# Four layers in one kernel: the next stage's first batch and weights are readied ahead, and the shared expert's first products are moved

## The diff under test

Each stage takes an object for the next one (`following`), allocated ahead on either side of the on-chip memory. In its last batch it loads the next stage's weights and batch 0, normalizes and transposes that batch, and copies it out of the accumulation banks; the next stage begins with it. This holds for layers 0 to 1, 1 to 2 and 2 to 3, and layer 2's attention loads the weights and rows of layer 2's finish and has GpSimd scale the weights. Layer 2's finish now has its loops unrolled and waits for its output banks tile by tile. The projections hold the values in two buffers instead of one. The shared expert's first products leave layer 3's finish: those of batches 2 and 3 run at the end of layer 3's projection, from transposed rows that are still in memory, and those of batches 0 and 1 run in the placing. Their activated results go to DRAM and are loaded by the finish, which now accumulates in four banks in place of two. The waits for the projection's stores move into the placing. The tables of layer 3's attention load in the experts' stage instead of the placing, and there ScalarE writes their constant rows.

The core of the diff:

```diff
+                    following.load_rows(sp, 0)
+                if b == 1:
+                    following.load_weights(sp)
...
+                    elif h == 3:
+                        following.moments(dve, 0)
+                    elif h == 4:
+                        following.fold(dve, 0)
+                    elif h == 5:
+                        following.scaled(dve, 0)
...
                 def turn_next(c):
+                    if b + 1 == NB:
+                        following.turn_first(pe, pT, c)
+                        return
...
+class Spectra:
...
+    def load_weights(self, sp):
+        dft, cor, inv, w1, b1, a1, bl1, cf, ident_d = self.sources
+        sp.dma_start(self.ident[:], ident_d).then_inc(self.ident_in, 16)
+        sp.dma_start(self.A1[:], a1).then_inc(self.lora_in, 16)
+        sp.dma_start(self.BL[:], bl1).then_inc(self.lora_in, 16)
+        sp.dma_start(self.CF[:], cf).then_inc(self.lora_in, 16)
+        sp.dma_start(self.DFT[:], dft).then_inc(self.dft_in, 16)
+        sp.dma_start(self.W[:], w1).then_inc(self.lora_in, 16)
+        sp.dma_start(self.COR[:], cor).then_inc(self.dft_in, 16)
+        sp.dma_start(self.INV[:], inv).then_inc(self.inv_in, 16)
+        sp.dma_start(self.BB[:], b1.partition_broadcast(P)).then_inc(self.bias_in, 16)
+
+    def load_rows(self, sp, b):
+        sp.dma_start(self.X[:], self.x_v[b]).then_inc(self.x_loaded, 16)
+
...
+    def turn_first(self, pe, banks, c):
+        if c == 0:
+            pe.wait_ge(self.ident_in, 16)
+        if c >= 2:
+            pe.wait_ge(self.xt_ready, c - 1)
+        for t in range(NT):
+            if c == 0:
+                pe.wait_ge(self.xf_ready, 2 * (t + 1))
+            ins = pe.transpose(banks[:, c % 2, t * P:(t + 1) * P], self.XF[:, t, c * P:(c + 1) * P], self.ident[:])
+        ins.then_inc(self.xt_psum, 1)
+
+    def features(self, act, banks, b):
+        for c in range(KC):
+            act.wait_ge(self.xt_psum, b * KC + c + 1)
+            act.activation(self.XT[:, c], banks[:, c % 2], ACT.Copy).then_inc(self.xt_ready, 1)
...
-            normed(0)
             folded_dense()
             dve.wait_ge(pads_set, 1)
             for b in range(NB):
                 lags(b)
                 folded_weights(b)
                 if b + 1 < NB:
-                    normed(b + 1)
+                    front.moments(dve, b + 1)
+                    front.fold(dve, b + 1)
+                    front.scaled(dve, b + 1)
+                else:
+                    following.statistics(dve, 0)
+                    following.norm(dve, 0)
...
-            turn(XF, (xf_ready, 0), 2, (xt_ready, 0), xt_psum)
             pe.wait_ge(dft_in, 32)
...
+class Shared:
...
+    ORDER = (2, 3, 0, 1)
+    WITH_ROWS = 2
...
+    def load_rows(self, sp, k):
+        sp.dma_start(self.XT[k % 2][:], self.xt_d[self.ORDER[k]]).then_inc(self.xt_loaded[k % 2], 16)
+
+    def up(self, pe, k, s, xt, bank):
+        if k:
+            pe.wait_ge(self.h_ready, 2 * k + s - 1)
+        for w in range(2):
+            for c in range(KC):
+                at = (w * KC + c) * P
+                ins = pe.matmul(bank[:, w], self.WS[:, s, at:at + P], xt[:, c], start=(c == 0), stop=(c == KC - 1))
+        ins.then_inc(self.h_psum, 1)
+
+    def silu(self, act, k, s, bank):
+        act.wait_ge(self.h_psum, 2 * k + s + 1)
+        if k:
+            act.wait_ge(self.h_ready, 2 * k + s - 1)
+        act.activation(self.A[:, s], bank[:, 0], ACT.Silu, bias=self.WS[:, s, WE - 2:WE - 1]).then_inc(self.act_ready, 1)
+
+    def gated(self, dve, k, s, bank):
+        if k >= 2 and s == 0:
+            dve.wait_ge(self.h_stored[k % 2], 16 * (k // 2))
+        dve.wait_ge(self.act_ready, 2 * k + s + 1)
+        dve.scalar_tensor_tensor(self.H[:, k % 2, s], bank[:, 1], self.WS[:, s, WE - 1:WE], self.A[:, s], ALU.add,
+                                 ALU.mult).then_inc(self.h_ready, 1)
+
+    def store(self, sp, k):
+        sp.wait_ge(self.h_ready, 2 * k + 2)
+        sp.dma_start(self.hs_d[self.ORDER[k]], self.H[:, k % 2]).then_inc(self.h_stored[k % 2], 16)
...
-        V = sb("V", [P, NG, NT, nk, VW])
+        V = [sb(f"V{i}", [P, NG, NT, nk, VW]) for i in range(2)]
...
+            if shared:
+                shared.load_rows(sp, Shared.WITH_ROWS)
+                for k in range(Shared.WITH_ROWS):
+                    shared.store(sp, k)
+            else:
+                stores.wait(sp)
...
+            if shared:
+                pe.wait_ge(shared.ws_in, 16)
+                pe.wait_ge(v_ready, NB * NT - 1)
+                pe.wait_ge(turned, (NB * NT - 1) * 4)
+                shared.up(pe, 0, 0, XT[Shared.ORDER[0] % 2], pA[:, 0])
             for k in range(NC):
                 turn_heads(NB * NT - 1, k)
+            if shared:
+                pe.wait_ge(v_ready, NB * NT)
+                pe.wait_ge(turned, NB * NT * 4)
+                shared.up(pe, 0, 1, XT[Shared.ORDER[0] % 2], pA[:, 1])
+                for k in range(1, Shared.WITH_ROWS):
+                    for at in range(2):
+                        shared.up(pe, k, at, XT[Shared.ORDER[k] % 2], pA[:, at])
             if gate:
                 pe.wait_ge(chit_ready, 1 + NB * NT)
...
+                    for e in range(2):
+                        sp.wait_ge(o_stored[e], 16 * ((n + 1 - e) // 2))
...
+class Finish2:
...
+    def load(self, sp):
+        sp.dma_start(self.ident[:], self.ident_d).then_inc(self.w_in, 16)
+        sp.dma_start(self.BB[:], self.b2.partition_broadcast(P)).then_inc(self.w_in, 16)
+        sp.dma_start(self.SB[:], self.sel_d.partition_broadcast(P)).then_inc(self.w_in, 16)
+        sp.dma_start(self.W[:], self.w2).then_inc(self.w_in, 16)
+        sp.dma_start(self.WO[:], self.wo).then_inc(self.w_in, 16)
+        self.load_rows(sp, 0)
+
+    def load_rows(self, sp, b):
+        sp.dma_start(self.XT[b % 2][:], self.xt_d[b]).then_inc(self.loaded[b % 2], 16)
+        sp.dma_start(self.X[b % 2][:], self.x_v[b]).then_inc(self.loaded[b % 2], 16)
+
+    def prepare(self, pool):
+        pool.wait_ge(self.w_in, 80)
+        for c in range(KC):
+            pool.tensor_tensor(self.W[:, c], self.W[:, c], self.SB[:], ALU.mult).then_inc(self.w_ready, 1)
...
+def finish2(nc, x_out, o_d, front, following):
...
+            load_heads(0)
+            front.load_rows(sp, 1)
+            load_heads(1)
+            following.load_weights(sp)
+            for b in range(2, NB):
+                sp.wait_ge(y_stored[b % 2], 16)
+                front.load_rows(sp, b)
+                load_heads(b)
+                if b == 2:
+                    following.load_rows(sp, 0)
...
-                    pe.wait_ge(y_ready, n * NT + NT)
...
+                    if b:
+                        pe.wait_ge(y_ready, (b - 1) * NT + t + 1)
                     for c in range(KC):
+                        pe.matmul(pO[:, t], XT[b % 2][:, c, t * P:(t + 1) * P], W[:, c], start=(c == 0), stop=False)
+                pe.wait_ge(ot_ready, b * KC + KC)
+                for t in range(NT):
+                    for c in range(KC):
+                        ins = pe.matmul(pO[:, t], OT[:, c, t * P:(t + 1) * P], WO[:, c], start=False,
+                                        stop=(c == KC - 1))
+                    ins.then_inc(out_psum, 1)
+                    if last:
+                        following.turn_first(pe, pT, t)
...
-            def up(b, s):
-                if b:
-                    pe.wait_ge(h_ready, 2 * b + s - 1)
-                for w in range(2):
-                    for c in range(KC):
-                        at = (w * KC + c) * P
-                        ins = pe.matmul(pH[:, s, w], WS[:, s, at:at + P], XT[b % 2][:, c], start=(c == 0),
-                                        stop=(c == KC - 1))
-                ins.then_inc(h_psum, 1)
...
+            for c in range(2):
+                turn_rows(0, c)
             for b in range(NB):
-                pe.wait_ge(xt_loaded[b % 2], 16 * (b // 2 + 1))
-                up(b, 0)
-                pe.wait_ge(o_loaded[b % 2], 16 * (b // 2 + 1))
-                turn_rows(b, 0)
-                turn_rows(b, 1)
-                up(b, 1)
-                turn_rows(b, 2)
-                turn_rows(b, 3)
-                for t in range(NT):
-                    n = b * NT + t
-                    if n >= 2:
-                        pe.wait_ge(y_ready, n - 1)
+                pe.wait_ge(h_loaded[b % 2], 16 * (b // 2 + 1))
+                for t in range(NT):
+                    if b:
+                        pe.wait_ge(y_ready, (b - 1) * NT + t + 1)
+                    for s in range(2):
+                        pe.matmul(pY[:, t], H[b % 2][:, s, t * P:(t + 1) * P], WD[:, s], start=(s == 0), stop=False)
+                    if t == 0:
+                        turn_rows(b, 2)
+                    if t == 1:
+                        turn_rows(b, 3)
+                    if t == 2:
+                        turn_gates(b)
+                for t in range(NT):
```

(108 more changed lines are left out.)

775 lines of the change are left out of this document (415 added, 360 removed).

## What the kernel has to compute

```python
# layer 0: linear attention with 8 selected heads, plus a base product and low-rank experts
# layer 1: autocorrelation by Fourier products, plus x @ W.T and low-rank terms
# layer 2: causal attention, 32 heads of 16, plus where(row and column selected, x @ weight.T + bias, 0)
# layer 3: causal attention, plus 16 routed experts (top 2) and one shared expert:
def step(y, p):
    w1, b1, w2, b2, w3, b3, ge = p
    h = jax.nn.silu(xt @ w1 + b1) * (xt @ w2 + b2)
    return (y + ge[:, None] * (h @ w3 + b3), None)
y, _ = jax.lax.scan(step, jnp.zeros_like(xt), (ew1, eb1, ew2, eb2, ew3, eb3, gate.T))
z = jax.nn.silu(xt @ sw1 + sb1) * (xt @ sw2 + sb2) @ sw3 + sb3     # shared, inner width 256
return (y + z).reshape(shape)
```

## The kernel as it stood

| what | before |
|---|---|
| median of three | 2344.63 us |
| the profiled execution, own time / span | 2347.42 / 2345.6 us |
| TensorE busy, mean granted clock | 2102.6 us (90%), 0.936 |
| TensorE busy in 400 to 440 us (layer 0 to 1) | 9.88 + 7.69 of 40 us, clock 0.88 and 0.61 |
| in 620 to 660 us (layer 1 to 2) | 10.55 + 5.49 of 40 us, clock 0.75 and 0.56 |
| in 740 to 800 us (layer 2's projection to attention) | 12.69 + 14.20 + 3.33 of 60 us |
| in 1160 to 1200 us (to layer 2's finish) | 8.13 + 5.79 of 40 us, clock 0.82 and 0.50 |
| in 1320 to 1340 us (layer 2 to 3) | 3.80 of 20 us, clock 0.58 |
| in 1540 to 1620 us (the placing) | 0.70 + 8.76 + 12.48 + 9.98 of 80 us, clock 0.50 to 0.59 |
| in 2180 to 2340 us (layer 3's finish) | 160 of 160 us, clock 0.92 and then 1.00 |
| layer 2's projection, TensorE's wait for ScalarE (c_CX, L1353) | 13.1 us, once |

### One profiled run, no edit

One profiled execution on the slowest core, in us unless ns is written; L12 is line 12 of the kernel. 1 busy time (PEld: TensorE's weight loads), 2 busy tenths in 40 slices (PEclk: granted clock), 3 DMA queues, 4 the chain that ended last, 5 costly groups with the idle time before them and its releaser, 6 DMA issues. The chain is left out here.

```text
span 2345.6 us, 30978 instructions
## 1 busy us (share of the span) xinstructions
PE 2102.6 (90%) x10053; PEld 1258.8 (54%) x10054; DVE 1169.9 (50%) x3021; ACT 713.5 (30%) x1199; POOL 331.6 (14%) x483
## 2 busy tenths in 40 slices
PE   7999999599788699999969699936997999999999
PEld 3444444355444377777634344425664777776444
DVE  1436446686665476776400255442335676764132
ACT  1111111254222155555500022201221555555110
POOL 1000100123234000000011022233442000000410
PEclk8999999899889699999979899967997999999999
DMA  6010110311158357666343436378444577676640
GB/s 275 0 54 16 39 36 0 129 54 54 55 173 184 100 98 119 111 123 118 59 171 125 165 100 201 115 253 224 143 145 107 94 133 127 123 131 153 222 145 31
DMA packets 143729, 276.24 MB, mean 118 GB/s; under 512 B 56861, under 2 KB 67237, under 8 KB 130502
## 3 DMA queue, kind: packets, MB, share of 16 engines
q1 hardware_dynamic: 131830, 241.03, 40.1%
q0 software_dynamic: 6560, 21.50, 3.5%
q10 hardware_dynamic: 5248, 12.59, 1.6%
HBM read 187.69 MB, written 83.17 MB: 115 GB/s over the span
## 5 line engine op out<-in xcount | busy, mean ns | idle before, releaser
L1800 ACT ACTIVATE g_PT<-g_pS 128x1024 f32<-128x1024 f32 (+1 forms) x192 | 166.1, 882 | 131.3 <-PE g_pS L1916 129.3
L1800 ACT ACTIVATE d_PT<-d_pS 128x1024 f32<-128x1024 f32 (+1 forms) x192 | 166.0, 882 | 128.9 <-PE d_pS L1916 126.7
L1836 DVE CUSTOM_DVE_ANT_0 g_MS<-g_pX,g_MASK 128x512 f32<-128x512 f32 (+1 forms) x256 | 152.5, 623 | 92.0 <-PE g_pX L1898 86.7
L1836 DVE CUSTOM_DVE_ANT_0 d_MS<-d_pX,d_MASK 128x512 f32<-128x512 f32 (+1 forms) x256 | 152.5, 623 | 91.9 <-PE d_pX L1898 86.5
L1898 PE MATMUL d_pX<-d_KS,d_QS 96*128 96x256 f32 (+3 forms) x512 | 162.6, 384 | 16.0 <-DVEq L1828 13.7
L1611 PE MATMUL f_pA<-f_W,f_XT 128*128 128x512 f32 x384 | 174.0, 595 | 0.8 <-ACT f_XT L1304 0.8
L1898 PE MATMUL g_pX<-g_KS,g_QS 96*128 96x256 f32 (+3 forms) x512 | 162.3, 383 | 12.7 <-DVEq L1828 10.4
L1914 PE MATMUL g_pS<-g_QS,g_KS 104*128 104x256 f32 (+3 forms) x512 | 134.2, 341 | 3.5 <-DMA g_QS<-g_MR 3.2
L1914 PE MATMUL d_pS<-d_QS,d_KS 104*128 104x256 f32 (+3 forms) x512 | 132.2, 337 | 1.0 <-ACT d_PT L1800 0.8
L476 PE MATMUL a_pO<-a_MW,a_SG 128*128 128x512 f32 x256 | 119.3, 604 | 0.0
L451 PE MATMUL a_pQ<-a_XT,a_WQ 128*128 128x512 f32 x256 | 115.6, 594 | 0.0
(11 more groups left out here) (376 smaller groups left out, 3651.0 us busy)
## 6 DMA issues: line engine op xcount, KB each, us to landing
d_QS<-c_q SPq DMA_DIRECT2D x64, 256.0 KB, 4.4
d_KS<-c_k SPq DMA_DIRECT2D x128, 128.0 KB, 5.5
g_QS<-f_q SPq DMA_DIRECT2D x64, 256.0 KB, 4.4
g_KS<-f_k SPq DMA_DIRECT2D x128, 128.0 KB, 5.5
m_W<-in_w SPq DMA_DIRECT2D x12, 1024.0 KB, 13.5
j_ys<-j_Y SPq DMA_DIRECT2D x48, 256.0 KB, 3.2
f_v<-f_V SPq DMA_DIRECT2D x4, 1088.0 KB, 4.6
g_V<-f_v SPq DMA_DIRECT2D x32, 136.0 KB, 2.9
```

The lines of the kernel that those rows point to most:

```text
L1800: act.activation(PT[i % 2][:, heads[0]:heads[-1] + 1, OFF[j]:OFF[j] + N], scores_of(u), ACT.Exp, scale=SCALE).then_inc(exp_ready, 1)
L1836: dve.tensor_tensor_reduce(MS[:, u, 0:N], maxima_of(i * TOPS, u)[:, 0], MASK[:, S - N:S], 1.0, -BIG, ALU.add, ALU.max, MX[:, t, h:h + 1]). ...
```

## Timing with the edit

The kernel now needs 3.7% less time.

| | before | changed |
|---|---|---|
| median of the runs, us | 2344.36 (2343.27 to 2346.94) | 2258.09 (2253.18 to 2265.05) |
| changed / before, 95% interval | | 0.9633 (0.9603 to 0.9662) |
| the profiled execution's own time / its span, us | 2347.42 / 2345.6 | 2265.05 / 2263.3 |
| TensorE's mean granted clock | 0.936 | 0.951 |

The kernel is 86 us faster. The forecast was 108 us, to 2237 us: the time lies 21 us above that and inside the range of 2210 to 2270. The changed kernel was run once more on another chip: 2253.08 us (2250.81 to 2258.19), ratio 0.9619 (0.9600 to 0.9638), span 2251.3.

The account below looks back on a forecast made before the run. The prediction took TensorE, never resting from 2180 us on, as the bound of the end. Its terms, -55 + 13 - 55 - 8 - 3 = -108 us, gave 2237 us, range 2210 to 2270.

Parts of the forecast that it names:

- The last stage: Layer 3's finish at the end: the shared expert's 128 first products, about 55 us of TensorE, all leave it.
- The value buffers: Layer 2's projection: two value buffers remove a 13.1 us wait, closing stores may take part back: -8 us.
- The boundaries: Starts of layers 1, 2, layer 2's finish and layer 3: shorter TensorE waits, -14, -15, -15 and -11, in all -55 us.
- the early release of banks: Layer 2's finish: it releases its banks tile by tile, -3 us.
- The step that failed: Stage tails before boundaries: transposes and VectorE's statistics move there, costing 3 to 4 us in layers 0 and 1.
- The placing: Before the token products: half the moved products enter, and the first expert tile comes about 13 us later: +13 us.
- The rival by which the kernel ends at 2355 us: Placing at half clock (55 us), expert weights behind it, boundaries keeping store waits: about 2355 us; chance of slower 0.02.

## Afterwards

### Why the forecast had the direction and the mechanism, and was 21 us too fast

**The main cause.** The shared expert's first products, 128 records of TensorE, left the last stage, which TensorE bounds: it fell from 162.8 to 107.9 us. Half of them went into 25 us in which TensorE had stood idle for stores and tables. With that move put back, and with it the order of the last stage and the place of its attention's tables, the kernel took 2292.0 us against 2253.1 on the same chip, so it is worth 38.9 us of the 91 gained there (2344.3 to 2253.1). Readying the next stage ahead of each boundary is worth about as much: with it put back the kernel took 2295.8 us, a gain of 51.1 us on the kernel before where the changed one gains 86.3 and 91.2, so 35 to 40 us. A second value buffer in the projections brings 8 us, by the profiles alone.

**The last stage, forecast -55 us.** The step said that all the time of the 128 moved records leaves it. It measured -54.9. The price came from the spacing of records of the same shape elsewhere in the trace, 0.43 us, and TensorE had no idle time there that could have taken it back.

**The value buffers, forecast -8 us.** The step said that layer 2's projection loses a 13.1 us wait of TensorE and that its closing stores take part of it back. The wait vanished and TensorE's gap behind the projection grew by 5.4 us: -8.1 in the kernel whose stages ready themselves as before. In the changed kernel's two profiles the stretch is 6.0 and 11.9 us shorter.

**The boundaries, forecast -55 us, with 3 more for the early release of banks.** The step said that four stages begin 11 to 15 us earlier each, with 6 to 10 us of wait left. Their first TensorE instructions had waited 82.8 us, and now wait 37.2. The starts of layer 1 and of layer 2's projection came together 28.9 us earlier (forecast 29), layer 2's finish gained 16.3 (forecast 18), layer 3's projection 8.3 (forecast 11), since it still loads the router's tables itself and waits 12.3 us for them. That is 53.5 us of 58, counted stage by stage; the whole kernel shows 35 to 40, net of what the next step left out. Part of the wait that is left in layer 2's finish, 9.2 us, isn't a floor: it loads the heads of batch 0 in its own stage (4.8 us to landing), though they were stored long before.

**The step that failed: what the work moved ahead costs the stage that takes it in.** The boundaries term held no price for the early loads but 3 to 4 us in layers 0 and 1, and nothing in layer 2's attention. That stage grew by 12.5 us in one profile and 7.9 in another. 6.4 to 7.4 us of it are the burst: SyncE issued 4.8 MB within 4 us, a 64 KB transfer of row maxima on ScalarE's queue, which the attention's next products need, was used 9.3 us after its issue, TensorE waited 4.6 us, and its clock in that tail was 0.87 instead of 1.00. With the same load split over the attention's last four groups the wait was gone and the tail took 31.25 us, as before the change (31.30), against 38.65. The Trainium skill, "DMA: Bandwidth & Descriptors", section "Queues, rings and completion order", says that each transfer engine takes turns packet by packet between the queues that have work. The trace agrees only so far: a queue of its own didn't keep the small transfer from being late beside the burst. The other 6 us of the first profile can't be put to the change: the attention starts at the granted clock 0.50, the 1.2 GHz level, and stays there about 25 us in one execution of the changed kernel and 40 in another. The kernel before has one profile (24 us); whether the change makes the long form more frequent isn't shown.

**The placing, forecast +13 us.** The step said that the moved products delay the first expert tile by 13 us. It was 15.6 us from the start of layer 3's projection (284.3 against 268.7 us with the move put back), and 4.2 more in the experts (186.65 against 182.5), in all 20. Two parts of the step were off. The token products were taken to stand at half clock whatever the change did; they took 7.8 instead of 13.9 us, because TensorE came to them from the shared products and not from waiting. The Trainium skill, "TensorE: Matmul & The Clock Gate", Part 1, says that sustained work brings TensorE to 2.4 GHz and idleness to 1.2; the granted clock of 0.99 in 1540 to 1560 us agrees, and the clock of 0.50 in two other kernels with the same placing doesn't, where it fell among the token products with TensorE busy just before (5.00 of 5 us in one of them). There they took 10.5 us, and the first expert tile came no later. So the time gained on them bought nothing, because of what the step left out. The last of the moved products' stores is issued behind the expert weights on SyncE, and the barrier waits for it. The next stage began 14.1 to 14.8 us after that store's issue in five profiles. After the placing's last cast it was 8 us in the changed kernel, before 1.0. With these stores on ScalarE's queue it began 10.0 us after the issue and 4.4 us after the cast. The kernel then took 2248.8 instead of 2253.1 us, a difference that the executions don't resolve. The Trainium skill, "DMA: Bandwidth & Descriptors", section "Queues, rings and completion order", gives ScalarE and SyncE queues of their own, between which each transfer engine takes turns. The trace agrees that a queue without the long load helps, 10.0 us instead of 14.4, though 10 us are left. In the experts the second gathered tile comes 6 to 7 us after TensorE is ready for it (before 2). Why is open: it goes with the move or with the tables of layer 3's attention, which now load there, as the run with the move put back has both as before (2 us, and the experts 182.5).

**The theory that fell.** The half clock at the start of layer 2's attention was put down to the idle gap before it, and so to the change, as the gap had grown from 13.7 to 16.7 or 19.9 us. With TensorE kept busy through the gap (1.2 us idle) the clock stayed up in it and fell to 0.50 in the attention's first groups, for 20 us; the kernel took 2255.9 us, no less. In another profile the gap was 19.1 us and the half clock held for 25 us all the same. What in those groups lowers it wasn't settled.

**The sum.** The step that failed and the placing carry nearly all of the miss. In the changed kernel's first profile the span is 82.3 us shorter, 25.7 less than forecast: 12.5 in layer 2's attention, 7 from layer 2's finish to the first expert tile, 4 in the experts, 2 in the value buffers, 2 in layer 2's finish, and 1 us or less each elsewhere, of both signs. About 6 of the 12.5 belong to that execution; in the changed kernel's second profile the span is 94.3 us shorter, 13.7 less than forecast. So how near the time came to the forecast is in part a matter of the execution. The rival by which the kernel ends at 2355 us (the moved products at half clock in the placing, each boundary keeping its wait) didn't come about: the placing ran at full clock with the moved products in it and no boundary kept its whole wait.

### What to carry to other kernels

In this kernel work taken out of a stage that its engine bounds was worth its spacing in full (54.9 of 55 us). The place that takes it in is to be priced separately, and by three things: the idle time it fills, the stores it leaves ahead of the next barrier, and the small transfers that share the time with its loads. A load of several MB made early is worth issuing in pieces between the groups of the running stage, and a last store on a queue with no long load ahead of it; both took away their wait in the profile (7.4 and 4.2 us), neither gain is resolved in the kernel's time. What the next stage needs first is worth loading ahead even when it is this stage's own output, if its first part was stored early; that wasn't tried here. What remains of a boundary when all is readied, here 7 to 9 us from last to first record of TensorE, belongs in the forecast.

### What the runs showed of the hardware that was not expected

- One execution of the same kernel holds the granted clock of 0.50 at the start of layer 2's attention for about 25 us, another for about 40. It is worth 6 us (337.9 against 343.5 for the same 2500 records), as much as the burst costs, and it can decide which of two profiles looks the better.
- In that stretch TensorE is recorded busy: in the kernel whose TensorE also had work through the gap before it, 18 matmuls filled 5.00 of 5 us at the clock 0.50. In the 5 us in which the clock fell, 760 to 765, TensorE was busy 3.29 us, behind a gap of 1.2 us. The Trainium skill, "TensorE: Matmul & The Clock Gate", Part 1, ties the low level to idleness; for the gaps of this kernel the trace agrees (clock 0.60 in the 20 us that hold the gap before the attention), for the groups that follow it doesn't, and neither for the token products. In the kernel with the boundaries put back TensorE was busy 5.00 of 5 us at clock 1.00 as they began, the clock fell at about 1590 us, and from 1591 on it was busy 6.00 of 6 us at 0.50. The measurement decides. In the changed kernel's first profile, with all engines' columns as above:

```profile
740.00:760.00 20.00, 2.79 (x8) 0.72 (x8) 3.47 (x12) 1.34 (x5) 0.59 (x2) 0.60 0.97 248
...
1540.00:1560.00 20.00, 20.00 (x93) 12.59 (x91) 16.51 (x22) 1.68 (x3) 7.01 (x2) 0.99 1.01 422
1560.00:1580.00 20.00, 2.03 (x9) 1.49 (x8) 1.08 (x5) 0.53 (x1) 6.41 (x18) 0.50 0.73 197
```

- The second line of these is the placing: its transfers run at 422 GB/s with a busy share of 1.01, while TensorE works without a break on operands already in memory. The full queues cost TensorE nothing there; what waits behind them pays, as the last store does, whose issue at 1554.85 us is followed by the next stage 14.1 us later.
